# VectorE turns the first layer's result rows in 32-column squares; SyncE's bulk loads move behind the query transfers

### What is the reference?

```python
q = hidden_state @ Wq + bq          # (32, 112, 512)
k = encoder_hidden_state @ Wk + bk  # (32, 375, 128)
v = encoder_hidden_state @ Wv + bv
scores = jnp.einsum('bkgld,bksd->bkgls', q, k) * scale
scores = scores + encoder_attention_mask[:, :, None, :, :]   # all zero here
attn = jax.nn.softmax(scores, axis=-1)
out = jnp.einsum('bkgls,bksd->bkgld', attn, v)
out = out @ Wo + bo
x = out + hidden_state
return (x - mu) * jax.lax.rsqrt(var + EPS) * gamma + beta
```

### Which lines change?

The four transposes of TensorE and ScalarE's copy are gone. VectorE turns the 16 squares of 128x512 `y` in one instruction, each square of 32x32 in place, so `yT` holds on partition 32q + p, at square a and place l, the element of row 32q + l and column 32a + p. `y` grows from 112 to 128 partitions. SyncE stores this with four transfers a batch, one for each 32 rows, in runs of 32 (the last 16) elements. The loads of `ctxT` and `xT` are issued after the last query terms of the slot. Some tables move by one piece.

```diff
-STEPS_AT = [[1, 1, 1, 1, 1, 1, 1, 1, 1, 1, 1, 1], [0, 1, 1, 1, 2, 1, 1, 1, 1, 1, 1, 1]]
+STEPS_AT = [[1, 1, 1, 1, 1, 1, 1, 1, 0, 2, 1, 1], [0, 1, 1, 1, 2, 1, 1, 1, 1, 1, 1, 1]]
-VALUES_AT = [[{1: (0, 1), 2: (2,)}, {1: (0, 1), 2: (2,)}], [{4: (0, 1), 5: (2,)}, {4: (0,), 5: (1,), 6: (2,)}]]
+VALUES_AT = [{1: (0, 1), 2: (2,)}, {4: (0,), 5: (1,), 6: (2,)}]
-COLUMNS_AT = [(9, 3), (7, 2)]
+COLUMNS_AT = [(8, 3), (7, 2)]
-QUERY_REST_AT = [10, 6]
+QUERY_REST_AT = [9, 6]
...
-    yT_d = nc.dram_tensor("yT_mid", (B, P, DC * S), F32, kind="Internal").ap()
+    yT_d = nc.dram_tensor("yT_mid", (B, D // SQ, SQ, S), F32, kind="Internal").ap()
...
-                src = xT_d if layer == 0 else yT_d
-                sp.dma_start(xT[:, :, p, :], src[b].rearrange("p (a b) -> p a b", a=DC)).then_inc(xT_in[p], 16)
+                if layer == 0:
+                    src = xT_d[b].rearrange("p (a b) -> p a b", a=DC)
+                else:
+                    src = yT_d[b].rearrange("(a q) p l -> (q p) a l", a=DC)
+                sp.dma_start(xT[:, :, p, :], src).then_inc(xT_in[p], 16)
...
-                sp.dma_start(yT_d[b], yT[:, :, :].rearrange("p a b -> p (a b)")).then_inc(yT_out[p], 16)
+                for q in range(SQUARES):
+                    rows = slice(SQ * q, min(SQ * q + SQ, S))
+                    sp.dma_start(yT_d[b][:, :, rows].rearrange("a p l -> p a l"),
+                                 yT[SQ * q:SQ * q + SQ, :, 0:rows.stop - rows.start]).then_inc(yT_out[p], 16)
...
-                if p == 1 and (not isinstance(proj, int) or 0 < proj + 1 < UNITS):
-                    after = lay[3] if not isinstance(proj, int) else 0 if proj + 1 < PER else 1
-                    for u in range(PAR):
-                        load_xT(u, proj + 1, after)
                 if isinstance(i, int):
                     next_layer(p, i)
-                if more and p == 0 and not (isinstance(ahead, int) and ahead + 1 == 0):
-                    load_ctx(o, ahead + 1, ...)
                 if m_ok:
                     load_x(p, main, lay[0])
                 if j_ok:
                     sp.wait_ge(k_p3[p], keys)
                     stack_terms(p, 0, ks[p], kp[p], 1)
-                if more and p == 1 and not (isinstance(ahead, int) and ahead + 1 == 0):
-                    load_ctx(o, ahead + 1, ...)
...
                     sp.wait_ge(q_p3[p], queries)
                     stack_terms(p, 0, qs[p], qp, 0, of=(2,))
+                if more and not (isinstance(ahead, int) and ahead + 1 == 0):
+                    load_ctx(o, ahead + 1, ...)
+                if p == 1 and (not isinstance(proj, int) or 0 < proj + 1 < UNITS):
+                    after = lay[3] if not isinstance(proj, int) else 0 if proj + 1 < PER else 1
+                    for u in range(PAR):
+                        load_xT(u, proj + 1, after)
...
-                def rows_out():
-                    act.wait_ge(t_ps[p], stored + 1)
-                    if not isinstance(stored, int) or 2 * stored + p > 0:
-                        need(act, yT_out[o], 16 * (stored + p))
-                    nc.scalar.copy(yT[:, :, :].rearrange("p a b -> p (a b)"), pv[:, 0:GL])\
-                      .then_inc(yT_ready[p], 1)
...
+                def turned_rows():
+                    dve.wait_ge(y_ready[p], stored + 1)
+                    if not isinstance(stored, int) or 2 * stored + p > 0:
+                        need(dve, yT_out[o], 16 * SQUARES * (stored + p))
+                    nc.vector.transpose(yT[:, :, :].rearrange("p a b -> p (a b)"), y[p][:, :]).then_inc(yT_ready[p], 1)
...
-                            if s_ok and lay[4] == 0:
-                                pe.wait_ge(yT_ready[p], stored + 1)
-                            elif j_ok:
+                            if j_ok:
                                 pe.wait_ge(k_evac[p], proj + 1)
...
-                    def transpose_rows():
-                        ...
-                        for t in range(DC):
-                            last = nc.tensor.transpose(pv[:, S * t:S * t + S], y[p][:, P * t:P * t + P], ident[0:S, 0:S])
-                        last.then_inc(t_ps[p], 1)
```

More of the change, by code:

```diff
@@ L19 @@
 P = 128
+SQ = 32
 DC = D // P
@@ L26 @@
 LOWEST = -3.0e38
+SQUARES = -(-S // SQ)
 UNITS = LAYERS * B // PAR
@@ L234, in cross_attention_two_layers @@
         zg = sb("zg", [S, D])
-        y = two(sb, "y", [S, D])
-        yT = sb("yT", [P, DC, S])
+        y = two(sb, "y", [P, D])
+        yT = sb("yT", [P, D // SQ, SQ])
         sc = [ps(f"sc{h}", [P, 512]) for h in range(2)]
@@ L262, in cross_attention_two_layers @@
         o_ps = two(sem, "o_ps")
-        t_ps = two(sem, "t_ps")
+        y_pad = sem("y_pad")
         mt_ps = two(sem, "mt_ps")
@@ L324, in load_xT @@
                 b, before = batch(p, n, layer), count(2 * n)
-                turned = count(16 * (n - PER) + 16) if layer == 1 else 0
+                turned = count(16 * SQUARES * (n - PER) + 16 * SQUARES) if layer == 1 else 0
                 need(sp, q_ps, before)
                 need(sp, yT_out[p], turned)
-                src = xT_d if layer == 0 else yT_d
-                sp.dma_start(xT[:, :, p, :], src[b].rearrange("p (a b) -> p a b", a=DC)).then_inc(xT_in[p], 16)
+                if layer == 0:
[3 more added lines that the diff above has]
+                sp.dma_start(xT[:, :, p, :], src).then_inc(xT_in[p], 16)
             def load_x(p, n, layer):
@@ L344, in store_y @@
                 dst = y_d if layer == 0 else out
-                sp.dma_start(dst[b], y[p][:, :]).then_inc(y_out[p], 16)
+                sp.dma_start(dst[b], y[p][0:S, :]).then_inc(y_out[p], 16)
             def store_yT(p, n):
@@ L374, in slot @@
                     stack_terms(o, 1, ks[o], kp[o], 1)
-                if a_ok:
                     stack_terms(o, 1, qs[o], qp, 0)
@@ L383, in slot @@
                     store_y(p, stored, lay[4])
-                if p == 1 and (not isinstance(proj, int) or 0 < proj + 1 < UNITS):
-                    after = lay[3] if not isinstance(proj, int) else 0 if proj + 1 < PER else 1
-                    for u in range(PAR):
-                        load_xT(u, proj + 1, after)
                 if isinstance(i, int):
                     next_layer(p, i)
-                if more and p == 0 and not (isinstance(ahead, int) and ahead + 1 == 0):
-                    load_ctx(o, ahead + 1, lay[3] if not isinstance(ahead, int) else 0 if ahead + 1 < PER else 1)
                 if m_ok:
@@ L396, in slot @@
                     stack_terms(p, 0, ks[p], kp[p], 1)
-                if more and p == 1 and not (isinstance(ahead, int) and ahead + 1 == 0):
-                    load_ctx(o, ahead + 1, lay[3] if not isinstance(ahead, int) else 0 if ahead + 1 < PER else 1)
-                if j_ok:
                     sp.wait_ge(q_p1[p], queries)
@@ L408, in slot @@
                     stack_terms(p, 0, qs[p], qp, 0, of=(2,))
+                if more and not (isinstance(ahead, int) and ahead + 1 == 0):
+                    load_ctx(o, ahead + 1, lay[3] if not isinstance(ahead, int) else 0 if ahead + 1 < PER else 1)
+                if p == 1 and (not isinstance(proj, int) or 0 < proj + 1 < UNITS):
+                    after = lay[3] if not isinstance(proj, int) else 0 if proj + 1 < PER else 1
+                    for u in range(PAR):
+                        load_xT(u, proj + 1, after)
                 if isinstance(i, int) and (p, i) == FIRST:
@@ L673, in slot @@
                         k_out()
-                    if k == TURNED_AT[p] and s_ok and lay[4] == 0:
-                        rows_out()
                     if k in QUERIES_AT[p] and QUERIES_AT[p][k][-1] % 2 == 1 and j_ok:
@@ L715, in _ @@
             last.then_inc(consts, 1)
+            for p in range(PAR):
+                nc.vector.memset(y[p][S // SQ * SQ:P, :], 0.0).then_inc(y_pad, 1)
+            dve.wait_ge(y_pad, PAR)
             dve.wait_ge(w_q, 16 * NQ)
@@ L731, in slot @@
                 o = 1 - p
-                plain = 0 if s_ok and lay[4] == 0 else 1
                 if first_values(p, i):
@@ L785, in result_rows @@
                     need(dve, y_out[p], 16 * stored)
-                    if not isinstance(stored, int) or 0 < stored <= PER:
-                        need(dve, t_ps[p], stored if lay[4] == 0 else PER)
-                    nc.vector.scalar_tensor_tensor(out=y[p][:, :], in0=zg[:, :], scalar=rstd[:, 0:1], in1=beta[lay[4]][:, :],
+                    nc.vector.scalar_tensor_tensor(out=y[p][0:S, :], in0=zg[:, :], scalar=rstd[:, 0:1], in1=beta[lay[4]][:, :],
                                                    op0=ALU.mult, op1=ALU.add).then_inc(y_ready[p], 1)
+                def turned_rows():
[3 more added lines that the diff above has]
+                    nc.vector.transpose(yT[:, :, :].rearrange("p a b -> p (a b)"), y[p][:, :]).then_inc(yT_ready[p], 1)
                 for k in range(PIECES):
@@ L798, in slot @@
                             deviation()
```

(6 more changed lines are left out.)

### What did one profiled run look like?

One profiled execution on the slowest core, in us unless ns is written; L12 is line 12 of the kernel. 1 busy time (PEld: TensorE's weight loads), 2 busy tenths in 40 slices (PEclk: granted clock), 3 DMA queues, 4 the chain that ended last, 5 costly groups with the idle time before them and its releaser, 6 DMA issues. The chain is left out here.

```text
span 1799.0 us, 35959 instructions
## 1 busy us (share of the span) xinstructions
PE 1722.9 (96%) x11009; PEld 1020.6 (57%) x11009; DVE 1247.1 (69%) x1680; ACT 1056.7 (59%) x2402; POOL 584.3 (32%) x1165
## 2 busy tenths in 40 slices
PE   4899999999999999999999999999999999999997
PEld 3465566565566565565565565565566565565542
DVE  6476776677776676776677776677776677776674
ACT  1465565565665666665666665566666555665653
POOL 1233332333332333332333332333333332332321
PEclk8899999999999999999999999999999999999998
DMA  9455554454544554545554544544544454544531
GB/s 281 133 147 143 147 136 115 131 142 124 145 134 119 135 141 126 144 133 132 135 145 125 143 114 118 132 132 115 144 126 109 126 130 114 142 127 101 129 86 42
DMA packets 224986, 235.88 MB, mean 131 GB/s; under 512 B 73738, under 2 KB 199940, under 8 KB 224164
## 3 DMA queue, kind: packets, MB, share of 16 engines
q1 hardware_dynamic: 204452, 205.82, 42.1%
q10 hardware_dynamic: 20480, 29.38, 6.9%
HBM read 101.39 MB, written 22.02 MB: 69 GB/s over the span
## 5 line engine op out<-in xcount | busy, mean ns | idle before, releaser
L744 DVE TENSOR_REDUCE mx<-ms 128x2 f32<-128x750 f32 x896 | 818.7, 929 | 482.9 <-PE ms L871 477.4
L610 ACT ACTIVATE probs<-sc 125x448 f32<-125x448 f32 x1536 | 750.4, 541 | 295.1 <-PE sc L842 286.6
L871 PE MATMUL ms<-ks,qs 96*128 96x375 bf16 (+1 forms) x2560 | 439.1, 325 | 30.1 <-DMA qs<-qp 27.3
L842 PE MATMUL sc<-qs,ks 99*125 99x448 bf16 x1536 | 442.3, 361 | 15.1 <-DMA qs<-mT 9.5
L842 PEld LDWEIGHTS sc<-qs,ks 99*125 99x125 bf16 x1536 | 190.1, 136 | 241.0 <-ACT probs L610 136.0
L892 PE MATMUL pv<-probs,vs 125*32 125x448 f32 x3072 | 320.0, 550 | 0.0
L871 PEld LDWEIGHTS ms<-ks,qs 96*128 96x128 bf16 (+1 forms) x2560 | 176.5, 98 | 208.8 <-issue 71.0
L934 PE MATMUL job<-wo,on 128*112 128x512 f32 x512 | 264.3, 598 | 5.7 <-POOL on L519 5.7
L959 PE MATMUL job<-xT,wq 128*128 128x224 f32 x1024 | 216.2, 354 | 0.9 <-ACT qf L650 0.9
L758 DVE RECIPROCAL orec<-osum 128x112 f32<-128x112 f32 x256 | 214.3, 839 | 0.9 <-DMA osum<-oraw 0.9
L618 ACT COPY oraw<-pv 128x448 f32<-128x448 f32 x128 | 68.1, 532 | 246.6 <-PE pv L892 246.6
(11 more groups left out here) (54 smaller groups left out, 955.5 us busy)
## 6 DMA issues: line engine op xcount, KB each, us to landing
ctxT<-in_ctxT SPq DMA_DIRECT2D x64, 750.0 KB, 5.8
qs<-qp SPq DMA_DIRECT2D x768, 56.0 KB, 2.8
ks<-kp SPq DMA_DIRECT2D x768, 46.9 KB, 2.7
osum<-oraw ACTq DMA_DIRECT2D x128, 112.0 KB, 2.9
oc<-oraw ACTq DMA_DIRECT2D x128, 112.0 KB, 3.4
mask<-in_mask SPq DMA_DIRECT2D x64, 164.1 KB, 3.1
xT<-in_xT SPq DMA_DIRECT2D x32, 224.0 KB, 3.7
xin<-in_x SPq DMA_DIRECT2D x32, 224.0 KB, 6.0
```

The costliest lines, as they stand in the source:

```text
L610: nc.scalar.activation(probs[0:KCS, k, j, :], sc[j][0:KCS, 0:GL], ACT.Exp)\
L744: nc.vector.tensor_reduce(mx[o][:, cols], ms[n % 2][:, :, 0:S2], AX_X, ALU.max).then_inc(max_done[o], 1)
L842: last = nc.tensor.matmul(sc[j][0:KCS, 0:GL], ks[p][0:KM, g, rows], qs[p][0:KM, g, :], start=True, stop=not masked)
L871: last = nc.tensor.matmul(to, qs[o][0:KT, group, cols], ks[o][0:KT, group, :], start=True, stop=not masked)
```

### How long did it take before?

| what | before |
|---|---|
| time, median of 3 | 1801.05 us |
| the profiled execution: its time, its span | 1800.77 us, 1799.0 us |
| TensorE matmul busy | 1722.9 us (96%) |
| VectorE busy | 1247.1 us (69%) |
| ScalarE busy | 1056.7 us (59%) |
| GpSimd busy | 584.3 us (32%) |
| DMA packets, all | 224,986 |
| store of the turned rows, first layer | 32 transfers of 224 KB, 2.0 us to landing |
| load of the context | 64 transfers of 750 KB, 5.8 us to landing |

### What happened to the run time?

Change in run time: -2.9%.

| | time, us | ratio to the kernel before, 95% interval |
|---|---|---|
| before | 1799.96 (median of 4) | |
| after | 1746.60 (1745.91 to 1748.84, 4 runs) | 0.9706 (0.9689 to 0.9723) |

The change takes 53 us off.

The account below looks back on a forecast made before the run. TensorE was taken to bound the kernel. The terms summed as 1801 - 12.3 (transposes) + 2 (VectorE's turn) - 8 (bulk loads moved) + 4 (small packets) = 1787 us, range 1776 to 1801 us.

Parts of the forecast that it names:

- That TensorE bounds the kernel: In two steady stretches of 541.8 us, TensorE is busy 533.4 and 531.5 us at full granted clock.
- The transposes, 12.3 us, all on the path: First layer: taking four transposes a slot from TensorE saves 0.385 us in each of 32 slots, 12.3 us.
- VectorE's turn, estimated at 0.63 us and charged 2 us in all: On VectorE, one turn of 128x512 elements takes about 0.63 us and mostly hides; 2 us charged in all.
- Bulk loads behind the query terms, credited with 8 us: SyncE's queue: loads after query terms recover about a third of some 0.45 us wait a slot, 8 us over 64 slots.
- Small packets, charged 4 us: Store of turned rows goes from 128 to 2,048 packets, 7.5 us per DMA engine; 4 us charged for terms caught behind.
- The strongest way to a slower kernel: small packets, and context loads that start too late for the keys' projection: First layer: TensorE waits 1 us in each slot, 32 us, giving 1813 us; chance of slower 0.13.

### Why was the prediction wrong?

The main cause of the measured gain is the place of one transfer. A slot is the work around one batch, and slots alternate between parity 0 and parity 1. In slots of parity 1, SyncE issued a 750 KB load of the context directly ahead of the query terms that TensorE needs first in the next slot. With this load alone moved behind them, the kernel before went from 1798.0 to 1768.2 us; with it alone put back, the changed kernel went from 1746.6 to 1776.5 us. With only a quarter of its bytes at the old place it took 1755.2 us, so 21 of these 30 us are the time of three quarters of its bytes, ahead in the queue. The place of the xT loads is a smaller part: with them alone put back to the head of the slot it took 1754.7 us.

- **That TensorE bounds the kernel** held. Its matmuls are busy for 96% of the span before and 97% after, at a granted clock of 1.00 in both steady stretches.
- **The transposes, 12.3 us, all on the path.** Right in size where nothing else holds TensorE: with SyncE's loads already moved, first-layer slots in the steady stretch fall by 0.44 us (parity 1) and 0.33 us (parity 0), 16 x 0.77 = 12.3 us, of which the moved tables may have some: second-layer slots, which have no transposes, fall by 0.04 and 0.05 us. But it isn't so by itself. With the loads left in their old place, the parity-1 slots did not shorten at all (25.50 to 25.81 us on average); TensorE reached the wait sooner and stood there longer. The whole of turn and tables was worth 9.7 us alone and 21 us on top of the moved loads. Of those 21 us, the sums over the traces put 14.8 in slots of the first layer, 5.2 in slots of the second and 2.3 ahead of the first slot, less 1.4 behind the last; what lies outside the steady slots was not taken apart.
- **VectorE's turn, estimated at 0.63 us and charged 2 us in all.** It takes 0.70 us, and nothing of the charge is seen: first-layer slots, with the turn, last exactly as long as second-layer slots without it. TensorE's wait for VectorE's maxima did rise, from 2.7 to 7.7 us over the kernel. But it is 1.7 us in the stretch with the turn and 1.7 us in the stretch without, so the moved tables make it and not the turn. From 257 to 1586 us it is 4.2 to 4.4 us in all five kernels with the moved tables, with either order of the loads, and the three with the old ones have no such row. The Trainium skill, page "Vector Engine (DVE) Microarchitecture Reference", section "The reshape front-end and per-opcode configuration", says the turn sustains one element per cycle and lane, so it should go with the row length as other operations do. The trace roughly agrees: 512 columns in 0.70 us are 1.36 ns a column, and 750 in 0.92 us, for the maximum, are 1.23 ns.
- **Bulk loads behind the query terms, credited with 8 us. This is the step that failed.** The forecast read the idle time rightly, 0.45 us a slot or some 30 us over 64 slots, and then gave back "about a third" of it, for which no row spoke. Nearly all went: idle time in the two stretches fell from 18.7 to 4.0 us, and the moves of SyncE took off 30.6 us alone and 41.7 us with the turn in place (1788.3 to 1746.6). The 30 us were themselves too low, as idle time hides a part of the wait: by these moves alone, steady parity-1 slots fell by 0.87 us in the first layer and 1.27 us in the second, 16 x 2.14 = 34 us. A row of SyncE's timeline would have shown one load, in one parity, 0.4 us ahead of the transfers that are waited for, and so that the whole wait could be at stake.
- **Small packets, charged 4 us.** Nothing of this is seen in the steady slots. The forecast took each of the further packets for 59 ns, the mean of all before, and so counted 7.5 us of each DMA engine's time a batch. The 62,976 further packets took 244 us on 16 engines together, 3.9 ns each, or 15 us of each engine's time in the whole kernel. The first layer, which stores turned rows in runs of 128 bytes, has slots of exactly the second layer's length (24.19 and 28.31 us), though the DMA engines' busy share is 0.53 there against 0.49. The four stores of a batch land in 1.9 us each; the single one landed in 2.0 us. The Trainium skill, page "DMA: Bandwidth & Descriptors", section "Specifications", puts the least size for full rate at 512 bytes; no run here changed the run length alone, so whether that holds here is not shown. Whatever the packets cost, it is spread over 16 engines that are half idle, and TensorE's waits have no row for this store.
- **The strongest way to a slower kernel: small packets, and context loads that start too late for the keys' projection.** It did not come. Of the packets see above; for the loads, the list of TensorE's waits in the kernel after has no row for the context, and the load lands in 4.9 us at the median instead of 5.8. The 7 us that were left were enough.

So the errors of size went the same way: the 8 us that were 30 to 42, and the charges of 4 and 2 us, of which the steady slots show nothing. Another error was of kind. Two terms were added as if each stood alone, where the one that shortens TensorE's work pays in parity-1 slots only once the one that brings its data sooner is in.

### What carries over to other kernels?

When TensorE waits for a small transfer, look what the same queue was given just before it: the bytes ahead of it are waited for too, and a bulk load that nobody needs soon belongs behind the small ones that somebody needs next. Moving one issue by a few places was worth more here than taking instructions off the busiest engine. Before crediting work taken from that engine, ask of each stretch whether it ends with a wait for data; there, less work only makes the wait longer until the data comes sooner.

### What was not expected of the hardware?

- A load ahead of the query terms may cost in two ways. In otherwise equal kernels, a first-layer slot was 0.98 us longer with 750 KB ahead and 0.27 us with 187.5 KB. This looks like a proportion to the bytes, but with the xT loads put back to the head of the slot instead, nothing stood directly ahead, the terms were issued 0.61 us later, and the slot was 0.23 us longer too. So the small part is probably the later issue and not the bytes.
- Busy time hid a part of the wait. In the kernel before, a pair of maxima began 0.99 us after the scores before them, where 0.38 is usual; that is 0.61 us lost, but the row shows 0.45 us as idle, since the scores' own 0.54 us run on past the 0.38 us after which the next usually starts. Distances between starts gave the whole loss.
- With the wait gone, parity-1 slots repeat to 0.01 us (24.18 to 24.19) over most of both layers; before, they scattered over 1.5 us (24.8 to 26.4). Over the same slots those of parity 0, which have no such wait, repeat to 0.01 us within a layer in both kernels, all but the one of 30.06 us.
